# A lambda-convolution kernel: VectorE's order in the image phase, and fewer small GpSimd steps per batch

**Profiler page.** How to read it: one execution, slowest core, us unless ns; L and a number is a source line. 1 busy time by engine, 2 the same in 40 slices (tenths; PEclk the granted TensorE clock), 3 DMA queues, 4 the chain that set the end, 5 groups by cost and what they waited for, 6 DMA issues and landing times.

```text
span 1533.0 us, 28096 instructions
## 1 busy us (share of the span) xinstructions
PE 1478.9 (96%) x10443; PEld 1237.9 (81%) x10443; DVE 1004.7 (66%) x1416; ACT 420.0 (27%) x721; POOL 681.2 (44%) x524
## 2 busy tenths in 40 slices
PE   6886989999999999999999999999999999999997
PEld 6885768888888888888888888888888888888886
DVE  5769876666666666666666666666666666666663
ACT  4664322222222222222222222222222222222220
POOL 6663264444444444444444444444444444444441
PEclk9998999999999999999999999999999999999999
DMA  8744411625324341526233343416253243424221
GB/s 276 251 134 100 86 56 35 118 62 107 69 62 89 89 89 54 90 62 116 62 89 62 89 89 79 92 34 116 62 109 69 62 89 89 89 57 86 62 55 27
DMA packets 338460, 134.68 MB, mean 88 GB/s; under 512 B 202640, under 2 KB 333824, under 8 KB 337920
## 3 DMA queue, kind: packets, MB, share of 16 engines
q1 hardware_dynamic: 338432, 134.31, 39.4%
HBM read 109.12 MB, written 25.17 MB: 88 GB/s over the span
## 4 chain that ended last, share of the span: by engine, by line
PE 92%; DVE 5%; POOL 2%; issue 1%; ACT 0%; DMA 0%; DVEq 0%; SPq 0%; POOLq 0%; ACTq 0%
PE ps_a L1096 78%; PE ps_b L1113 8%; PE ps_b L989 3%; PE ps_a L979 1%; PE ps_a L1080 1%; DVE bn L676 1%; DVE q_stats L697 1%; POOL q_diag L475 0%; DVE e_lo L710 0%; DMA x_main<-in_x 0%; DVE v_nat L882 0%; DVE bn L679 0%; POOL s_buf L460 0%; DVE v_stats L691 0%; DVE pos L805 0%
## 5 line engine op out<-in xcount | busy, mean ns | idle before, releaser
L1096 PE MATMUL ps_a<-v_hi,e_hi 128*128 128x512 f32 x1736 | 683.1, 393 | 6.1 <-DVE pos L805 5.9
L1096 PE MATMUL ps_a<-v_hi,e_lo 128*128 128x512 f32 x1736 | 676.7, 390 | 0.0
L1096 PEld LDWEIGHTS ps_a<-v_hi,e_hi 128*128 128x128 f32 x1736 | 326.4, 188 | 76.5 <-issue 6.6
L1096 PE MATMUL ps_a<-b_lo,e_hi 128*128 128x512 f32 x992 | 386.5, 390 | 0.0
L1096 PEld LDWEIGHTS ps_a<-v_hi,e_lo 128*128 128x128 f32 x1736 | 326.6, 188 | 66.1
L569 ACT ACTIVATE e_hi<-e_nat 128x512 fp32r<-128x512 f32 x310 | 196.2, 633 | 595.2 <-PE ps_a L1096 588.5
L475 POOL TENSOR_TENSOR q_diag<-qn,row_mask 128x1024 f32<-128x1024 f32 x128 | 254.4, 2009 | 206.2 <-PE ps_b L1113 205.0
L471 POOL TENSOR_TENSOR e_nat<-e_nat,s_buf 128x512 f32<-128x512 f32 x62 | 81.0, 1306 | 523.5 <-DVE e_lo L705 523.5
L705 DVE TENSOR_TENSOR e_lo<-e_nat,e_hi 128x512 fp32r<-128x512 f32 x310 | 295.1, 952 | 0.3
L1096 PE MATMUL ps_a<-t_lo,e_hi 128*128 128x512 f32 x744 | 290.2, 390 | 0.0
L772 DVE TENSOR_TENSOR pos<-ps_a,content 128x512 f32<-128x512 f32 x186 | 128.7, 692 | 175.0 <-PE ps_a L1096 172.7
(11 more groups left out here) (126 smaller groups left out, 862.9 us busy)
## 6 DMA issues: line engine op xcount, KB each, us to landing
e_nat<-in_L_conv_E SPq DMA_DIRECT2D x128, 512.0 KB, 4.9
res<-in_x SPq DMA_DIRECT2D x64, 256.0 KB, 6.7
out_dram<-res SPq DMA_DIRECT2D x64, 256.0 KB, 4.8
x_main<-in_x SPq DMA_DIRECT2D x24, 512.0 KB, 4.6
q_dram<-q_nat SPq DMA_DIRECT2D x4, 2048.0 KB, 7.8
q_blk<-q_dram SPq DMA_DIRECT2D x32, 256.0 KB, 5.3
x_more<-in_x SPq DMA_DIRECT2D x8, 512.0 KB, 9.0
gam_q<-in_L_conv_gamma_q SPq DMA_DIRECT2D x8, 0.1 KB, 8.0
```

What stands on the lines that cost most here:

```text
L1096: ins = nc.tensor.matmul(BANK_OF[i], e[:, i, j].rearrange("p n k -> p (n k)"), v[:, j], start=(STARTS[i] and j == 0 and n == 0), stop=(STO ...
```

**Old kernel.**

- time, median of 3 runs: 1535.9 us (1535.89 to 1537.47)
- the profiled execution, its own time: 1534.77 us
- its span, mean granted TensorE clock: 1533.0 us, 0.992
- TensorE matmuls busy: 1478.9 us (96%)
- TensorE weight loads busy: 1237.9 us (81%)
- VectorE busy: 1004.7 us (66%)
- ScalarE busy: 420.0 us (27%)
- GpSimd busy: 681.2 us (44%)

**Computes.**

```python
B, C, H, W = 32, 128, 32, 32          # n = m = 1024 positions, k_dim 16, 4 heads, v 32
xg = group_norm(x, groups=32)         # over 4 channels and 1024 pixels
xf = xg.reshape(b, n, d)              # a row of 128 tokens, not a transpose
keys = xf @ Wk.T;  softmax_keys = softmax(keys, axis=1)
values  = bn(xf @ Wv.T, gamma_v, beta_v, axes=(0, 2))        # one mean per position
queries = bn((xf @ Wq.T).reshape(b, n, k, h).transpose(0, 2, 1, 3), gamma_q, beta_q, axes=(0, 2, 3))
content_lambda   = einsum('bmk,bmv->bkv', softmax_keys, values)
position_lambdas = einsum('nmk,bmv->bnkv', E, values)        # nearly all of the work
content_output   = einsum('bknh,bkv->bhvn', queries, content_lambda)
position_output  = einsum('bknh,bnkv->bhvn', queries, position_lambdas)
return x + (content_output + position_output).reshape(b, d, n1, n2)
```

**Patch.** In each batch the scaling of the mean square, the sign of the mean and the sum over the four parts of an image go from GpSimd to VectorE: two `tensor_scalar` steps follow the squares, a `tensor_reduce` takes the place of the copy out of PSUM, and five small GpSimd steps are left of nine. The add of epsilon to the variance of the values also goes to VectorE. VectorE's list is written out: statistics of queries and values are cut into pieces and put between moments and reads of averages. TensorE does the second average before the first transposes; the turning and spreading of the key maxima go to fixed images. ScalarE's exponentials of groups 0 and 1 and GpSimd's key shift of group 1 come later.

```diff
--- before.py
+++ after.py
@@ -79,10 +79,10 @@
         bet_v = sb("bet_v", [P, J])
         gam_q = sb("gam_q", [P, 1])
         bet_q = sb("bet_q", [P, 1])
-        gn_tot = sb("gn_tot", [P, SLOTS, 3])
         gn_var = sb("gn_var", [P, SLOTS])
         gn_sq = sb("gn_sq", [P, SLOTS])
         gn_bias = sb("gn_bias", [P, SLOTS])
+        gn_out = sb("gn_out", [P, SLOTS, 3])
         gn_rstd = sb("gn_rstd", [P, SLOTS])
         minus_half = sb("minus_half", [P, SLOTS])
         q_stats = sb("q_stats", [P, KD, A, 6])
@@ -116,8 +116,6 @@
         early = ExitStack()
         bn6 = sb("bn6", [P, SLOTS, 2, 2, 3], stack=early)
         v_stats = sb("v_stats", [P, J, A + 1, 6], stack=early)
-        gn_out = sb("gn_out", [P, SLOTS, 2, 2, 3], stack=early)
-        gn_half = sb("gn_half", [P, SLOTS, 2, 3], stack=early)
         early.close()
         q_blk = sb("q_blk", [P, 2 * QT, BH])
 
@@ -415,15 +413,11 @@
             def norm_images(k):
                 sl = slots(k)
                 pool.wait_ge(gn_read, k + 1)
-                link(pool.tensor_tensor(gn_half[:, sl], gn_out[:, sl, 0], gn_out[:, sl, 1], ALU.add))
-                link(pool.tensor_tensor(gn_tot[:, sl], gn_half[:, sl, 0], gn_half[:, sl, 1], ALU.add))
-                link(pool.tensor_tensor(gn_sq[:, sl], gn_tot[:, sl, 1], gn_tot[:, sl, 1], ALU.mult))
-                link(pool.tensor_scalar(gn_var[:, sl], gn_tot[:, sl, 2], 4.0 / (J * D), EPS, ALU.mult, ALU.add))
-                link(pool.tensor_tensor(gn_var[:, sl], gn_var[:, sl], gn_tot[:, sl, 0], ALU.add))
+                link(pool.tensor_tensor(gn_sq[:, sl], gn_out[:, sl, 1], gn_out[:, sl, 1], ALU.mult))
+                link(pool.tensor_tensor(gn_var[:, sl], gn_out[:, sl, 0], gn_out[:, sl, 2], ALU.add))
                 link(pool.tensor_tensor(gn_var[:, sl], gn_var[:, sl], gn_sq[:, sl], ALU.subtract))
                 link(pool.tensor_tensor(gn_rstd[:, sl], gn_var[:, sl], minus_half[:, sl], ALU.pow))
-                link(pool.tensor_tensor(gn_bias[:, sl], gn_tot[:, sl, 1], gn_rstd[:, sl], ALU.mult))
-                link(pool.tensor_scalar(gn_bias[:, sl], gn_bias[:, sl], -1.0, 0.0, ALU.mult, ALU.add))
+                link(pool.tensor_tensor(gn_bias[:, sl], gn_out[:, sl, 1], gn_rstd[:, sl], ALU.mult))
                 for i in range(sl.start, sl.stop):
                     xi = x_in(i)
                     pool.tensor_scalar(xi, xi, gn_rstd[:, i:i + 1], gn_bias[:, i:i + 1],
@@ -445,7 +439,6 @@
 
             def values_rstd():
                 pool.wait_ge(v_var_ready, 1)
-                link(pool.tensor_scalar(v_var[:], v_mv[:, :, 1], EPS, None, ALU.add))
                 pool.tensor_tensor(v_rstd[:], v_var[:], minus_half[:, 0:J], ALU.pow).then_inc(v_rstd_ready, 1)
 
             def queries_rstd():
@@ -482,11 +475,11 @@
                 if k == 5:
                     shift_keys(0)
                 if k == 7:
-                    shift_keys(1)
                     sum_keys(0)
+            shift_keys(1)
             shift_keys(2)
+            values_rstd()
             sum_keys(1)
-            values_rstd()
             pool.memset(lam_diag[:], 0.0).then_inc(lam_zeroed, 1)
             sum_keys(2)
             sum_keys(3)
@@ -590,11 +583,15 @@
                     read_xt(8 * a + i, i, a == 0)
                     if i > 0:
                         read_proj(8 * a + i - 1, a, i - 1, a % QS)
-                    if i == 1 and a > 1:
-                        exp_keys(a - 2)
+                    elif a > 0:
+                        read_proj(8 * a - 1, a - 1, G - 1, (a - 1) % QS)
+                    if (a, i) == (2, 3):
+                        exp_keys(0)
+                    if (a, i) == (3, 7):
+                        exp_keys(1)
                     if i > 1 and i % 2 == 0 and a == A - 1:
                         first_hi(0, i // 2 - 1)
-                read_proj(8 * a + G - 1, a, G - 1, a % QS)
+            read_proj(B - 1, A - 1, G - 1, (A - 1) % QS)
             first_hi(0, 3)
             exp_keys(2)
             act.wait_ge(v_affine, 1)
@@ -666,23 +663,26 @@
             nc.vector.tensor_copy(same_k[:].rearrange("p (m k) -> p m k", k=KD),
                                   fold[:].unsqueeze(1).to_broadcast([P, TN, KD])).then_inc(same_k_ready, 1)
 
-            def gn_moments(k, behind_first=None):
-                sl = slots(k)
-                for s in range(sl.start, sl.stop):
-                    if behind_first and s == sl.start + 1:
-                        behind_first()
-                    dve.wait_ge(x_loaded[s], 16 * (BATCHES[k][0] // SLOTS + 1))
+            def gn_moments(k, part=None):
+                b, count = BATCHES[k]
+                for i in part or range(count):
+                    sl = (b + i) % SLOTS
+                    dve.wait_ge(x_loaded[sl], 16 * (b // SLOTS + 1))
                     for half in range(2):
-                        ins = nc.vector.bn_stats(bn6[:, s, half].rearrange("p e s -> p (e s)"), x_in(s)[:, half * BANK:(half + 1) * BANK])
+                        ins = nc.vector.bn_stats(bn6[:, sl, half].rearrange("p e s -> p (e s)"),
+                                                 x_in(sl)[:, half * BANK:(half + 1) * BANK])
+                if part and part.stop < count:
+                    return
                 link(ins)
-                sets = bn6[:, sl].rearrange("p b h e s -> p (b h e) s")
-                nc.vector.tensor_tensor(sets[:, :, 0], sets[:, :, 1], sets[:, :, 1], ALU.mult).then_inc(gn_stats, 1)
+                sets = bn6[:, slots(k)].rearrange("p b h e s -> p (b h e) s")
+                link(nc.vector.tensor_tensor(sets[:, :, 0], sets[:, :, 1], sets[:, :, 1], ALU.mult))
+                nc.vector.tensor_scalar(sets[:, :, 1], sets[:, :, 1], -1.0, None, ALU.mult)
+                nc.vector.tensor_scalar(sets[:, :, 2], sets[:, :, 2], 4.0 / (J * D), EPS, ALU.mult, ALU.add).then_inc(gn_stats, 1)
 
             def gn_finish(k):
-                sl = slots(k)
                 dve.wait_ge(gn_summed, k + 1)
-                nc.vector.tensor_copy(gn_out[:, sl].rearrange("p b h e s -> p (b h e s)"),
-                                      gn_ps[:, 0:12 * BATCHES[k][1]]).then_inc(gn_read, 1)
+                nc.vector.tensor_reduce(gn_out[:, slots(k)], gn_ps[:, 0:12 * BATCHES[k][1]].rearrange("p (b n s) -> p b s n", n=4, s=3),
+                                        AX.X, ALU.add).then_inc(gn_read, 1)
 
             def value_stats(a, at, images=range(G)):
                 dve.wait_ge(values_read, 8 * a + images.stop)
@@ -696,9 +696,6 @@
                 for k in ks:
                     ins = nc.vector.bn_stats(q_stats[:, k, a], q_nat[:, a % QS, :, k].rearrange("p j g h -> p j (g h)"))
                 return ins
-
-            def query_stats(a):
-                some_query_stats(a, range(KD)).then_inc(q_stats_done, 1)
 
             def split_lo(p, i, slot):
                 dve.wait_ge(e_hi_ready, p * NP + i + 1)
@@ -745,21 +742,41 @@
                 value_stats(a, a)
                 keys_max(a)
 
-            between = {4: lambda: group(0), 6: lambda: group(1), 8: lambda: group(2)}
-            inside = {5: 0, 7: 1}
-            gn_moments(0)
-            for k in range(len(BATCHES)):
+            for k in range(4):
+                gn_moments(k)
                 gn_finish(k)
-                if k in inside:
-                    keys_top(inside[k])
-                    gn_moments(k + 1, lambda: copy_key_top(inside[k]))
-                    query_stats(inside[k])
-                elif k + 1 < len(BATCHES):
-                    gn_moments(k + 1)
-                if k in between:
-                    between[k]()
-            some_query_stats(2, range(4))
+            gn_moments(4)
+            gn_moments(5, range(0, 2))
+            gn_finish(4)
+            gn_moments(5, range(2, GB))
+            group(0)
+            some_query_stats(0, range(0, 5))
+            gn_finish(5)
+            some_query_stats(0, range(5, 7))
+            keys_top(0)
+            some_query_stats(0, range(7, 9))
+            copy_key_top(0)
+            gn_moments(6)
+            some_query_stats(0, range(9, 14))
+            gn_finish(6)
+            gn_moments(7)
+            some_query_stats(0, range(14, KD)).then_inc(q_stats_done, 1)
+            value_stats(1, 1)
+            gn_finish(7)
+            keys_max(1)
+            gn_moments(8)
+            some_query_stats(1, range(0, 6))
+            gn_finish(8)
+            some_query_stats(1, range(6, 8))
+            keys_top(1)
+            some_query_stats(1, range(8, 10))
+            copy_key_top(1)
+            keys_max(2)
+            value_stats(2, 2)
+            some_query_stats(1, range(10, KD)).then_inc(q_stats_done, 1)
+            value_stats(A - 1, A - 1, range(GB))
             keys_top(2)
+            some_query_stats(2, range(0, 2))
             copy_key_top(2)
 
             def evacuate_head(p):
@@ -854,15 +871,14 @@
```

(22 more changed lines are left out.)

**Outcome.** The edit saved 0.98% of the run time.

The kernel after takes 1521.84 us (median of 4 runs, 1521.64 to 1522.36), beside 1536.68 us before in the same series (1535.89 to 1537.53). The ratio is 0.9902, with a 95% interval of 0.9889 to 0.9915: 14.8 us faster.

The account below looks back on a forecast made before the run. TensorE should set the pace of the image phase, the first 117 us, held up in places by other engines; the remaining 1,410 us is untouched. Savings of 2.8 + 5 + 1.8 = 9.6 us gave 1526.3 us, range 1522 to 1531 us.

Parts of the forecast that it names:

- The start: Before image 2: with the second average moved ahead, image 2 starts near 18 instead of 20.9 us, 2.8 us saved.
- The waits between: Image phase, 20 to 112 us: of the other 6.7 us of TensorE's waits about 5 us come back.
- ScalarE's 3.5 us: Image phase, 20 to 112 us: projections wait 3.5 us for ScalarE's copy; ScalarE still has its exponentials to fit in.
- The sum: Whole kernel: savings of 2.8 + 5 + 1.8 = 9.6 us, so about 1526.3 us.
- The end: End of image phase: half of 3.18 us value statistics moves into a gap; about 1.8 us saved.
- The way to the other side: Image phase: VectorE's longer list reads late, phase ends no earlier, small steps add 4 us: 1540 us; slower, chance 0.04.

**Why the prediction had the direction right and the size too small.**

**The main cause.** TensorE set the pace of the image phase except at a handful of places where an in-order list of another engine held it, and the change cleared most of these: the stretch from the start of image 2 to the end of the last projection became 10.55 us shorter. Two parts of the change carry this. One is VectorE's list. With VectorE's list of before put back into the kernel after (sixteen query statistics, 5.31 us, ahead of the read of an average; the last value statistics all at the end; the turning of one key maximum at its earlier image) the kernel took 1531.87 us, 10.0 us more than 1521.84 us. The other is a change of ScalarE's list that the description of the change does not name: at the border of two groups of eight images ScalarE now copies the transposes of the new image before it reads the last projection of the old group. Undone alone in the kernel after, that costs 4.4 us (1526.24 us).

These two prices are not shares of the gain. With the 2.8 us that the start costs when undone they make 17.2 us, and 14.8 us were measured. At two borders the wait for ScalarE and the wait for VectorE stood one behind the other, and part of the 10.0 us is a lower clock behind longer waits (behind one of 3.11 us sixteen projections took 2.92 instead of 1.94 us), which the profiled execution of the kernel before does not show up to 112 us. By the intervals between images in that execution ScalarE's order cost 4.3 us and VectorE's late reads 3.7 us. The later key shift on GpSimd, the later exponentials on ScalarE, the halved value statistics and the moved key maximum were not undone each by itself.

**GpSimd had a part in VectorE's lateness.** In the kernel before the square of the moments, just ahead of the sixteen statistics, took 2.44 and 2.45 us beside GpSimd's key shift, where it takes 0.17 us at its shortest. By the trace, without these 2.3 us the average would have been read before the projections needed it; TensorE waited 1.58 and 1.60 us there. The change also moves the second of these key shifts behind the last image. With VectorE's list of before in the kernel after, the square and the two steps behind it still took 2.1 us at that place, beside GpSimd's key sums, and TensorE waited 2.41 us. No run separates the place of the statistics from this hold.

**The start, forecast at 2.8 us, from the second average moved ahead of the first transposes.** The traces show 1.6 us (image 2 at 19.44 instead of 21.03 us, which the prediction had as 20.9). Two things were wrong. The third batch's moments were forecast to start near 12 us, but VectorE's square and the two new steps behind it ran beside GpSimd's first normalisation and took 0.81, 0.21 and 1.03 us, where the square alone had taken 0.17 us; so the average came at 12.86 and the moments at 13.59 us. TensorE then reached the third batch's average at 19.27 us straight from the first image's projections, without a wait, so an earlier average alone would not have brought image 2 to 18 us. And the move of the average is not the only cause: with it undone alone the kernel took 1522.18 us and image 2 started at 19.85 us, with only the small steps undone 1522.64 and 19.20 us, and with both 1524.63 and 20.83 us. Each makes up for the other at the start; about 1.2 us of the last run's 2.8 us are three later images, which the nine small steps make late.

**The waits between, forecast at 5 us of 6.7 us.** This is the step that failed most: the term was mis-sized, since the stretch from image 2 to the last projection became 10.55 us shorter. I took the waits of TensorE as the view of waits lists them, 1.17 and 1.58 us each, where the intervals between images were 1.44 and 1.84 us too long; I left out the key maximum's crossings over TensorE (1.4 us won) and the small gaps (1.2 us). And I put ScalarE's 3.5 us down to its exponentials and expected them to stay in part. They came from its order at the three borders, which the diff shows, and went wholly, 4.3 us by the intervals: with that order alone put back, the same three waits are in the trace again, 3.5 us. The sum also had no term for TensorE's clock; what that hides is under what stays open.

**The places depend on one another, which the sum did not say.** ScalarE's order alone in the kernel before won nothing (1537.86 beside 1537.32 us): at the second and third border TensorE only stood longer at the next read of VectorE, 3.05 us instead of 1.58 us, and behind it ran at a mean granted clock of 0.71, then, behind a wait of 4.06 us, 0.63 and 0.52. The 1.4 us of the first border went to a clock of 0.76 at the start, behind a wait of 1.97 us. The engine's two levels are 2.4 and 1.2 GHz; a mean of 0.52 is nearly the lower one throughout. The Trainium skill, "TensorE: Matmul & The Clock Gate", section "HAM oscillation — how this bites in real kernels", describes bursts of matmuls between DMA waits that each begin at the lower clock. The traces agree in part: here the waits are for another engine's list, and the kernel before stayed at 1.00 through its waits of 1.2 to 1.6 us at the borders, where the kernel with ScalarE's order alone, with its longer ones, did not. But the length of the wait alone does not decide it: the kernel before also stayed at 1.00 behind 2.61 us at the start, and the other fell to 0.76 behind 1.97 us at the same place.

**The end, forecast at 1.8 us.** By the start of the values' mean and variance it is 2.1 us (4.29 us behind the last projection before, 2.23 us after), from the halved value statistics. But GpSimd's root and its key sums now meet VectorE's tiny steps for the scale: one took 1.20 us instead of 0.17, another 0.58 instead of 0.17. At the first normalised values 1.1 us of it is given back, 13.1 us ahead instead of 14.2 us. The last projection ends 12.1 us ahead, so the end brought 1.0 us net where 1.8 us were forecast.

**The way to the other side** (VectorE's longer list late for an average, 1540 us) did not come: in the kernel after VectorE stood ready at the averages and waited for TensorE four times, 5.2 us in all, between 20 and 112 us.

**What stays open.** The two profiled executions differ by 12.4 us (1534.77 and 1522.36 us), the medians by 14.8 us. By the traces the kernel after is 13.1 us ahead at the first normalised values, and 12.4 us are left at the end. The kernel before varies from 1534.44 to 1539.47 us, and the mean granted clock of its span is lowest in its slowest run (0.989, at 1539.47 us) and highest in its fastest of that series (0.991, at 1534.50 us); the kernel after stays within 0.7 us at 0.992 to 0.993. That the kernel before loses the other 2.4 us to a lower clock behind its waits fits this, but where it does is not shown, since its profiled execution, 1534.77 us, lies near the lower end of its range. The start cannot be ruled out: with the start of before in the kernel after, the five runs lay within 0.13 us, but with the start of before and ScalarE's new order in the kernel before, a profiled execution of 1539.45 us lost 1.4 us there to a clock of 0.76.

**What to carry to other kernels.**

Measure a pacing engine's loss as the interval between equal pieces of its work minus the undisturbed interval, and place by place, not by the sum of its listed waits. Ask of each place which engine's list holds it and what the next one behind it is: a repaired wait that ends at the next late read brings nothing, and in these traces one wait of 3.05 us cost more than two of 1.17 and 1.58 us, since slower running followed it. Undoing one part of a change at a time gives its price beside the other parts, and such prices need not add up to the gain. Read the diff of every engine's list for order, also where its description names another engine.

**What the runs showed of the hardware.**

VectorE's tiny steps can be stretched several times over while GpSimd works on large tiles. In the kernel after the square of the moments (128x16) takes 0.17 us at its shortest and 1.13 us at its longest, and the two one-input steps behind it up to 1.15 and 1.33 us; the long ones run beside GpSimd's normalisation, whose single pieces take 1.2 us, or beside its key sums. Beside the key shift of 2.35 us the square took 2.44 us in the kernel before. The moments themselves are not stretched: eight take 4.83 us beside the normalisation. The timeline of the kernel before, VectorE beside GpSimd:

```profile
63.39 2.44 DVE L679 TENSOR_TENSOR bn<-bn 128x16 f32<-128x16 f32 x1
63.44 2.35 POOL L434 TENSOR_TENSOR keys<-keys,key_spread 128x1024 f32<-128x1024 f32 x1
```

The Trainium skill, "GPSIMD Engine Reference", section "8. Key points", says that GpSimd "Shares its SBUF interfaces with VectorE — contention with DVE instructions in a 2-port perf mode or with two SBUF inputs". For the square, whose two inputs are the same tile, the traces agree, with the figures above; the one-input steps were held as well. A short step that leads to the pacing engine is thus to be priced at the length of what GpSimd may be doing then, here 1.2 to 2.4 us, and not at 0.17 us. The kernel after has 9.8 us more of VectorE busy in its first 100 us than the one with the nine small steps back on GpSimd (84.88 and 75.10 us). At the start that made an average later; after that no average waited for VectorE's moments, since VectorE had the room.
